# Dealing the 64 token-and-gate products of the expert-choice layers out among the first two up products

### Which function is being tuned?

```python
x = x + 0.5 * _L0_ffn_ref(_layernorm(x), router_w, w1, b1, w2, b2)
...
def _L0_ffn_ref(x, router_w, w1, b1, w2, b2):
    capacity = max(1, int(Sz * CAP_FACTOR / E) + 1)            # 65, E = 8
    scores = softmax(einsum('bsd,ed->bse', x, router_w))
    gate_vals, sel_idx = top_k(swapaxes(scores, 1, 2), capacity)
    tokens = x[b_idx, sel_idx]                                 # (b, e, 65, 128)
    h = gelu(einsum('becd,edh->bech', tokens, w1) + b1)        # 512 hidden
    y = einsum('bech,ehd->becd', h, w2) + b2
    out = zeros_like(x).at[b_idx, sel_idx].add(y * gate_vals[..., None])
```

### Which lines change?

`turn_slots` now does one group of eight products (one sequence, four of the experts, two chunks of tokens) and is called eight times: behind each of the four chunks of up(0) and of up(1). The products themselves, their number and their targets stay. The signal that half of an up product is ready is raised on that half's second chunk, ahead of the group that follows it. The wait for the tokens and gates now stands behind the first chunk of up(0), and the signal that the slots are done comes from the last group, behind up(1).

```diff
-            def up(e):
+            def up(e, group=None):
                 pe.wait_ge(W["buffers"]["s_wl"], e + 1)
                 ...
                     for c in range(2 * half, 2 * half + 2):
                         ins = three(pe, ps_h[:, c, 0:NW], weights(e), (slice(None), 0, slice(c * P, (c + 1) * P)), tokens, True, True)
+                        if c % 2 == 0 and group is not None:
+                            turn_slots(group + c)
                     ins.then_inc(s_up[half], 1)
+                    if group is not None:
+                        turn_slots(group + c)
...
-            def turn_slots():
-                pe.wait_ge(s_tg, 2)
-                for b in range(BATCH):
-                    for e in range(E):
-                        for c in range(CH):
-                            ins = pe.matmul(by_slot[:, b, e, :], at[:, b, c, e, :], tg[:, c * BATCH + b, e, :], start=c == 0, stop=c == CH - 1)
-                ins.then_inc(s_slot, 1)
+            def turn_slots(group):
+
+                if group == 0:
+                    pe.wait_ge(s_tg, 2)
+                b, part = divmod(group, 2)
+                for e in range(part * EB, (part + 1) * EB):
+                    for c in range(CH):
+                        ins = pe.matmul(by_slot[:, b, e, :], at[:, b, c, e, :], tg[:, c * BATCH + b, e, :], start=c == 0, stop=c == CH - 1)
+                if group == 2 * BATCH - 1:
+                    ins.then_inc(s_slot, 1)

             for step in range(E + 3):
                 if step < E:
-                    up(step)
-                if step == 0:
-                    turn_slots()
+                    up(step, FC * step if step < 2 else None)
```

### Where does the old version spend its time?

One profiled execution on the slowest core, in us unless ns is written; L12 is line 12 of the kernel. 1 busy time (PEld: TensorE's weight loads), 2 busy tenths in 40 slices (PEclk: granted clock), 3 DMA queues, 4 the chain that ended last, 5 costly groups with the idle time before them and its releaser, 6 DMA issues. The chain is left out here.

```text
span 632.1 us, 10024 instructions; the slowest of 8 cores (626.0 to 632.1 us)
## 1 busy us (share of the span) xinstructions
PE 555.3 (88%) x3544; PEld 459.1 (73%) x3544; DVE 461.7 (73%) x1122; ACT 371.7 (59%) x560; POOL 155.7 (25%) x146
## 2 busy tenths in 40 slices
PE   4399987999857998889999987999997959999996
PEld 3298866777636998667888856888876847888884
DVE  3859857777547386869999967676873476988885
ACT  2269525777622575577787834666654318777774
POOL 4686854010042344100000865101000120000000
PEclk9989969999976799798999999999999979999999
DMA  7421201111000000145633000100100001111111
GB/s 181 123 67 39 63 2 33 26 27 36 1 0 1 1 2 2 33 103 137 130 84 111 20 0 17 35 18 22 31 2 1 1 1 52 52 59 41 33 35 34
DMA packets 27943, 26.18 MB, mean 41 GB/s; under 512 B 4095, under 2 KB 21139, under 8 KB 27894
## 3 DMA queue, kind: packets, MB, share of 16 engines
q1 hardware_dynamic: 27894, 25.54, 15.1%
HBM read 21.27 MB, written 0.59 MB: 35 GB/s over the span
## 5 line engine op out<-in xcount | busy, mean ns | idle before, releaser
L668 DVE CUSTOM_DVE_ANT_0 ec_sums<-ec_ps_s,k_within 128x256 f32<-128x256 f32 x128 | 48.3, 421 | 20.9 <-PE ec_ps_s L849 20.4
L1035 ACT ACTIVATE ec_pT<-ec_ps_t 128x512 f32<-128x512 f32 x64 | 38.2, 599 | 31.3 <-PE ec_ps_t L871 30.3
L662 DVE TENSOR_REDUCE b_mx<-b_ps_s 128x2 f32<-128x512 f32 x64 | 43.2, 687 | 18.1 <-PE b_ps_s L849 18.0
L1035 ACT ACTIVATE b_pT<-b_ps_t 128x512 f32<-128x512 f32 x64 | 37.9, 598 | 20.7 <-PE b_ps_t L862 20.0
L432 ACT ACTIVATE f_h<-f_ps_h 128x1024 f32<-128x1024 f32 x36 | 36.8, 1028 | 17.9 <-PE f_ps_h L261 17.9
L432 ACT ACTIVATE d_h<-d_ps_h 128x1024 f32<-128x1024 f32 x36 | 36.6, 1027 | 15.4 <-PE d_ps_h L261 15.4
L442 ACT ACTIVATE d_hh<-d_h 128x1024 fp32r<-128x1024 f32 x36 | 37.2, 1057 | 7.1 <-DVE d_h L487 7.0
L442 ACT ACTIVATE f_hh<-f_h 128x1024 fp32r<-128x1024 f32 x36 | 38.0, 1062 | 5.0 <-DVE f_h L487 4.8
L862 PE MATMUL b_ps_t<-b_qm,b_kz 128*128 128x256 f32 x128 | 36.0, 317 | 3.5 <-DVE b_qm L676 2.2
L496 DVE TENSOR_TENSOR f_hl<-f_h,f_hh 128x1024 fp32r<-128x1024 f32 x32 | 38.8, 1222 | 0.1
L496 DVE TENSOR_TENSOR d_hl<-d_h,d_hh 128x1024 fp32r<-128x1024 f32 x32 | 37.9, 1221 | 0.3
(11 more groups left out here) (545 smaller groups left out, 1726.8 us busy)
## 6 DMA issues: line engine op xcount, KB each, us to landing
k_rawstack<-in_L_ffn_w SPq DMA_DIRECT2D x12, 256.0 KB, 3.5
k_rawstack<-in_L_ffn_routed_up SPq DMA_DIRECT2D x8, 256.0 KB, 2.8
k_rawstack<-in_L_ffn_routed_down SPq DMA_DIRECT2D x8, 256.0 KB, 3.2
d_gates_wide<-gate_rows SPq DMA_DIRECT2D x8, 256.0 KB, 5.2
d_xT<-gate_rows SPq DMA_DIRECT2D x8, 256.0 KB, 3.7
f_gates_wide<-gate_rows SPq DMA_DIRECT2D x8, 256.0 KB, 3.5
f_xT<-gate_rows SPq DMA_DIRECT2D x8, 256.0 KB, 3.4
b_kz<-b_ks SPq DMA_DIRECT2D x28, 64.0 KB, 2.0
```

The lines of the kernel that those rows point to most:

```text
L662: ins = dve.tensor_reduce(mx[:, u, :], ps_s[:, head % 2, :, :], AX.X, ALU.max)
L668: ins = dve.tensor_tensor_reduce(sums[:, head % 2, c, :], ps_s[:, head % 2, c, :], dist["within"][:, c, :], 1.0, LOWEST, ALU.add, ALU.max, ...
L1035: act.activation(pT[:, head % (QUADS * HG), :, :], ps_t[:, head % 2, :, :], ACT.Exp, scale=SM_SCALE).then_inc(sem["probs"], 1)
```

### How fast was the old version?

| | before |
|---|---|
| median of 3 runs, us | 634.36 (633.9 to 634.38) |
| profiled execution, its own time, us | 634.0 |
| its span on the slowest core, us | 632.1 |
| spans of the eight cores, us | 626.0 to 632.1 |
| PE, DVE, ACT, POOL busy in the span | 88%, 73%, 59%, 25% |
| mean granted TensorE clock, by core | 0.953 to 0.958 |

### What did the forecast say?

The prediction took PE to set the pace, its clock halved behind the small products. Holding the clock would gain 2.8 us in layer c and 0.2 us in a, 3.0 us in sum: 631.4 us, between 629.6 and 634.3 us.

### What happened to the run time?

Slower: a run takes 1.3% more time than it did.

The changed kernel takes 642.12 us (median of 4 runs, 640.88 to 643.54), the kernel before 634.13 us beside it: a ratio of 1.0132, 95% interval 1.0107 to 1.0156. It is slower by about 8 us, and outside the predicted range. One of the four runs (643.09 us) was in the chip's slower state, with one die at a lower clock; the ratios in this document are estimated from the fast runs and are not the quotients of the medians. The profiled execution is the quickest of the four, 640.88 us; its slowest core took 639.0 us, against 632.1 us in the profile before.

The account below looks back on a forecast made before the run.

Parts of the forecast that it names:

- the large products hold the clock: Layers a and c: large products dealt among the small ones keep PE's granted clock from halving; 2.8 us in c.
- The sum with the clock held: up(0), up(1) and all small products: 1.45 + 1.45 + 4.16, about 7.0 us, against 9.2 us in layer c.
- the 4.16 us of the sum: Time of the small products in layer a, used as their share of the about 7.0 us.
- Late slots and late signals: Second half's gelu signalled some 1.6 us later, hl ready before down(0); layer a's slots about 1.5 us later, leaving 0.2 us gain.
- The other side: Clock falls some 3.3 us after the first small product; about 3 us more in a, 1.6 in c: 639 us; slower 0.13.

### Why was the prediction wrong?

**The main cause.** The 64 small products, dealt out in eight groups among the large ones, make TensorE's granted clock fall to 1.2 GHz, and the mixture doesn't let it rise again; it came back only 4 to 6 us after the last small product (before the change: 3 to 6 us). In layer a the low clock then lasted 6.8 to 17.1 us on six of the eight cores, and the layer (from up(0) to its last transposes) grew from 44.8 to 47.9 us in the mean; in layer c it lasted 10.2 or 13.7 us on seven, and the layer grew from 44.8 to 47.6 us. Before, the small products stood in one run of 4 to 5 us; the clock fell within it or up to 1.3 us behind the start of its last product, and with the dense work that followed it was low for 3.4 us in layer a (6.8 on one core, no fall on two) and 6.8 us in layer c. When each large product of the dealt stretch was done twice, 24 more in each layer, the clock stayed up through the stretch on all eight cores and the kernel took 638.3 us instead of 642.1, with 5.6 us more of TensorE work.

**The step that failed: that the large products hold the clock.** The prediction took it from a window of layer c in which TensorE was busy 1.16 of 2 us and the clock stayed at 1.00. That window was dense work with one short pause in it. The dealt stretch is another thing: TensorE is busy 2.00 of 2.00 us, but for half of that with products of four columns. Neither the busy share nor an absence of pauses tells what the clock does. In 13 of 16 cases (two layers, eight cores) it fell; in layer a of two cores and layer c of one it held, with the same instructions.

**The sum with the clock held came out, in part by luck.** It gave 7.0 us from up(0) to down(0) and a gain of 2.8 us in layer c, 0.2 us in layer a. The three cases that kept the clock took 7.08 us. Rows of one of them (core 1 of the changed kernel, layer c) and of core 1 of the kernel before, where the clock held in layer a:

```profile
214.19 0.36 PE L259 MATMUL c_ps_h<-c_chosen_hi,w_wh 128*128 128x260 f32 x1 [0.84 <-ACT c_chosen_hi L1389]
...
221.27 0.36 PE L259 MATMUL c_ps_yt<-c_hh,w_wh 128*128 128x260 f32 x1
```

```profile
36.76 3.89 PE L1692 MATMUL a_ps_yt<-a_tg,a_at 128*65 128x4 f32 x64
40.52 0.37 PE L259 MATMUL a_ps_h<-a_chosen_hi,w_wh 128*128 128x260 f32 x1
```

At full clock the run of 64 takes 3.76 us to the next large product, not the 4.16 us of the sum, which came from a run whose end was at half clock; all of up(0), the run and up(1) took 6.8 us there. Dealing them out thus costs 0.28 us by itself, a term that the sum put at nothing, and the two errors nearly cancel. The one core that kept the clock in layer c did the layer in 42.0 us against 44.7 to 45.0 before, a gain of 2.7 us; the two that kept it in layer a took 44.6 us against a mean of 44.8. Layer a doesn't gain because the slots are ready later, and VectorE, which splits weights and spreads tokens behind them, loses its slack: cores 1 and 5 of the kernel before, which also kept the clock there, took 43.6 and 43.5 us. VectorE took up the slots 7.3 us behind the start of up(0) on core 2 with the change, and 5.5 us on core 5 before, and from there it worked with gaps of at most 0.2 us until about 69 us on both.

**Late slots and late signals are not the cause.** With the small products in one run behind up(1) the slots come as late as with the change at full clock, and the kernel took 634.9 us, the time of the kernel before. With the change's order and signals, but each large product of the dealt stretch done twice, the clock held and layer c took 45.0 us in the mean, 0.2 us more than before with 2.8 us more to do.

**The other side was named, and priced too low.** The prediction gave 639 us for a clock that falls all the same, with 3 us more in layer a and 1.6 us in layer c. Measured are up to 7 us in a (cores 0 and 1, 51.6 and 51.9 us against a mean of 44.8) and about 4 us in c (seven cores lost the clock; five of them took 48.6 to 48.8). It let the clock fall 3.3 us behind the first small product and stay low to the end of down(0). But on those five cores it fell after 1.7 to 1.8 us, and in layer a on cores 0 and 1 after 0.5 and 0.8 us; and there it came back 4.6 to 6.2 us behind the start of down(0), which takes 2.75 us at half pace. The time is that of the slowest of eight cores, so that a loss on most of them is paid nearly in full. This step should have had more than a chance of 0.13.

**A rule on the clock beside the traces.** The Trainium skill's page "TensorE: Matmul & The Clock Gate" (Part 1, "What's actually happening") states that "the default state is throttled, and activity releases the throttle", and that the point at which the clock changes depends on where the first matmul lands. The traces agree that it varies: in layer a of the changed kernel the clock fell 1.5 to 6.6 us behind the start of up(0) on six cores of one execution, and not at all on two. The same page of the Trainium skill (in "HAM oscillation") ties a fall in a real kernel to pauses of TensorE. Here it fell with 2.00 of 2.00 us busy, and the measurement decides.

**What stays open.** Which cores keep the clock in the dealt stretch was not settled. The changed kernel also lost 1.3 us in the mean between layers a and c. That stretch took 123.6 to 129.1 us over the cores of all five profiled kernels, and it tends to be longer where the clock is low in it for longer: 17.1 us of low clock went with 123.7 us, 37.5 us with 129.1 us. In the changed kernel the low clock there lasted 32.2 us in the mean, before 28.5 us. Why it lasted longer was not isolated by any run.

### What carries over to other kernels?

Products of few columns are cheap to count and can be dear to mix: here, dealing them among large ones thinned out the dense work that held TensorE's clock, and cost more (642.1 us) than one run of them that dense work follows at once (634.1 us). Before such a change read the granted clock window by window, on every core, in a stretch with the same mixture, not in one with the same busy share. Where a kernel's time is that of its slowest core, an outcome that differs between cores is priced at its bad end.

### What was not expected of the hardware?

More work made the changed kernel faster: 24 large products added in each of the two layers, whose results nobody reads, took the time from 642.1 to 638.3 us, for the clock's sake; the kernel before, without them, stays the fastest of the three.

Going to and fro between small products and large ones costs some time even at full clock. In the changed kernel a chunk of three large products with its group of eight small ones takes 0.89 us (7.08 us for eight, on the cores that kept the clock). Dealt finer, two, four and two behind each single large product, the same chunk takes 0.99 us, as the first products of two chunks show in layer c of core 1, whose clock had not yet fallen:

```profile
215.77 0.36 PE L1657 MATMUL c_ps_h<-c_chosen_hi,w_wh 128*128 128x260 f32 x1
...
216.76 0.37 PE L1657 MATMUL c_ps_h<-c_chosen_hi,w_wh 128*128 128x260 f32 x1
```

At half clock it is 1.84 us (the same core, from 218.80 us on) against 1.63 us (the changed kernel's core 4, from 42.39 us on). With 24 such changes in a layer instead of 8, that is 0.8 us more for a layer at full clock and 1.7 us at half clock, an estimate from these distances for eight chunks.
